# A fixed list for where the row-maximum events stand in the attention steps

## The edit

The events were dealt in proportion to a step's width plus 600, over units, and each step's share was cut in two, in front of and behind the values. Counting events in (front, behind), steps 0 to 9 had (1,1), (1,2), (1,1), (1,1), (1,1), (1,1), (2,1), (1,1), (2,0), (1,1). Now a list gives three counts a step: between the two pairs of scores, in front of the values, and behind them. The order of the events, their buffers and the number done before the first step stay. On VectorE the events behind any work of a step are those of the second and third place.

```diff
-SHARES = [width + 600 for _, _, width in HALF_STEPS]
-
-def events_until(g):
-
-    done_by = LEAD + round(PER_QUAD * (1 + sum(SHARES[0:g % NS + 1]) / sum(SHARES)))
-    return min(len(UNITS), g // NS * PER_QUAD + done_by)
+EVENTS = [(0, 1, 1), (0, 1, 1), (1, 1, 1), (0, 1, 1), (0, 1, 1), (0, 1, 1), (0, 1, 1), (0, 1, 1), (1, 1, 1), (0, 1, 1)]
 
 def events():
 
-    first = lambda u: UNITS[u][0] == "turnmax" or UNITS[u][5] == 0
-    ahead, of_step, u = [], [], 0
-
-    def upto(end):
-        nonlocal u
-        took = []
-        while u < end:
-            if first(u):
-                took.append(u)
-            u += 1 if UNITS[u][0] == "turnmax" else 2
-        return took
-
-    ahead = upto(events_until(0) - PER_QUAD // NS)
+    first = [u for u, v in enumerate(UNITS) if v[0] == "turnmax" or v[5] == 0]
+    ahead = sum(u < PER_QUAD + LEAD for u in first)
+    of_step, n = [], ahead
     for g in range(STEPS):
-        end = events_until(g)
-        of_step.append([upto((u + end + 1) // 2), upto(end)])
-    return ahead, of_step
+        ends = list(itertools.accumulate(EVENTS[g % NS], initial=n))
+        of_step.append([first[a:b] for a, b in zip(ends, ends[1:])])
+        n = ends[-1]
+    return first[:ahead], of_step
...
                     elif kind == "step":
-                        if what + 1 < STEPS:
-                            for pair in range(2):
-                                scores(what + 1, pair)
-                        for u in OF_STEP[what][0]:
-                            event(u)
-                        values(what)
-                        for u in OF_STEP[what][1]:
-                            event(u)
+                        for gap in range(3):
+                            if gap == 2:
+                                values(what)
+                            elif what + 1 < STEPS:
+                                scores(what + 1, gap)
+                            for u in OF_STEP[what][gap]:
+                                event(u)
```

More of the change, by code:

```diff
@@ L1 @@
+import itertools
 from contextlib import ExitStack
@@ L1224, in _ @@
                 for kind, what, items in SCHEDULE:
-                    parts = OF_STEP[what] if kind == "step" else [[], []]
+                    parts = OF_STEP[what] if kind == "step" else [[], [], []]
                     if kind == "pre":
@@ L1234, in _ @@
                         work(ITEMS[i])
-                    for u in parts[1]:
+                    for u in parts[1] + parts[2]:
                         event(u)
```

## The computation

```python
x = x + 0.5 * ffn(layernorm(x), w1, s1, w2, s2, w3, s3)   # 4-bit weights, hidden 1376, silu(a) * b
x = x + attention(layernorm(x), wq, wk, wv, wo)
x = x + 0.5 * ffn(layernorm(x), w1, s1, w2, s2, w3, s3)

# attention: 32 heads of 16, T = 1024, rotary positions, causal
scores = einsum('bqhd,bkhd->bhqk', xq, xk) * hd ** -0.5
scores = where(causal, scores, -1e30)
probs = softmax(scores, axis=-1)
out = einsum('bhqk,bkhd->bqhd', probs, xv) @ wo.T
```

## The kernel as it stood

| What | Value |
|---|---|
| Time, median of 3 | 1476.41 us (1475.2 to 1478.46) |
| The profiled execution | 1477.28 us, its span 1475.5 us |
| TensorE (PE) busy | 1418.6 us, 96% |
| VectorE (DVE) busy | 810.6 us, 55% |
| ScalarE (ACT) busy | 502.1 us, 34% |
| Maxima into `max_half` from `psc`, 313 of them | 655 ns each |
| Maxima into `max_half` from `fb`, 135 of them | 624 ns each |
| One full-width maximum (128x512) in the quad read | 0.68 or 0.69 us |

### Profiler output for the unedited kernel

The page is one execution under the profiler, slowest core; times in us unless marked ns, Lnnn a source line. Parts: engine busy times, 40 slices in busy tenths (PEclk is TensorE's granted clock), DMA queues, the critical chain, the costliest instruction groups (busy, mean ns, idle before and its releaser), DMA issues.

```text
span 1475.5 us, 23228 instructions
## 1 busy us (share of the span) xinstructions
PE 1418.6 (96%) x9220; PEld 999.7 (68%) x9220; DVE 810.6 (55%) x1424; ACT 502.1 (34%) x705; POOL 415.5 (28%) x490
## 2 busy tenths in 40 slices
PE   5899999999999999899999999999999999999999
PEld 4777778778877767445444445544587788888887
DVE  6764344542433375688888888887153222434222
ACT  4442230121111110566666666666521111111111
POOL 4431112753213241722323322231311121121111
PEclk9999999999999999999999999999999999999999
DMA  8337976787567575934334435532046567555753
GB/s 289 143 143 285 337 268 224 271 287 254 202 197 255 190 241 186 253 75 106 85 67 104 98 72 132 104 74 81 26 171 232 193 247 262 210 201 185 269 183 134
DMA packets 78154, 270.65 MB, mean 183 GB/s; under 512 B 14624, under 2 KB 26592, under 8 KB 56544
## 3 DMA queue, kind: packets, MB, share of 16 engines
q1 hardware_dynamic: 58848, 226.95, 44.5%
q0 software_dynamic: 9984, 25.44, 6.9%
q10 hardware_dynamic: 9216, 16.78, 3.4%
HBM read 204.11 MB, written 64.49 MB: 182 GB/s over the span
## 4 chain that ended last, share of the span: by engine, by line
PE 85%; DVE 5%; ACT 3%; DMA 2%; issue 2%; POOL 1%; ACTq 1%; SPq 0%; POOLq 0%; DVEq 0%
PE fb L1410 56%; PE po L1609 9%; PE psc L1565 7%; DVE max_half L1199 3%; PE fb L1565 2%; PE pst L1591 2%; PE fb L1591 2%; DMA slot<-slots_scratch 2%; PE fb L1531 2%; PE fb L1455 1%; PE psc L1531 1%; ACT probs L1356 1%; ACTq L1333 1%; POOL gs L977 1%; PE psc L1550 1%
## 5 line engine op out<-in xcount | busy, mean ns | idle before, releaser
L1410 PE MATMUL fb<-xh,slot 128*128 128x512 f32 (+1 forms) x1664 | 531.6, 394 | 11.2 <-DVE ub L1118 3.6
L1410 PEld LDWEIGHTS fb<-xh,slot 128*128 128x128 f32 (+1 forms) x1664 | 309.5, 186 | 84.9 <-issue 5.1
L1410 PE MATMUL fb<-xl,slot 128*128 128x512 f32 (+1 forms) x832 | 324.6, 390 | 0.0
L966 POOL TENSOR_TENSOR gs<-gb,gs 128x512 fp32r<-128x512 f32 (+1 forms) x88 | 113.5, 1290 | 530.3 <-ACT gs L1313 530.2
L1410 PE MATMUL fb<-slot,gs 128*128 128x512 f32 (+1 forms) x1020 | 242.5, 395 | 1.8 <-DMA slot<-slots_scratch 1.2
L1410 PEld LDWEIGHTS fb<-slot,gs 128*128 128x128 f32 (+1 forms) x1020 | 190.6, 189 | 46.9 <-issue 6.2
L1199 DVE TENSOR_REDUCE max_half<-psc 128x1 f32<-128x512 f32 (+3 forms) x313 | 196.9, 655 | 34.4 <-PE psc L1565 16.9
L1356 ACT ACTIVATE probs<-pst 128x1024 f32<-128x1024 f32 (+1 forms) x160 | 150.6, 941 | 152.6 <-PE pst L1531 102.2
L1288 ACT ACTIVATE th<-fb 128x512 f32<-128x512 f32 (+1 forms) x88 | 52.5, 596 | 439.4 <-PE fb L1410 434.6
L1410 PEld LDWEIGHTS fb<-xl,slot 128*128 128x128 f32 (+1 forms) x832 | 154.9, 186 | 32.7
L1118 DVE SCALAR_TENSOR_TENSOR ub<-th,fb 128x512 f32<-128x512 f32 (+1 forms) x88 | 60.4, 687 | 207.7 <-ACT th L1288 207.7
(11 more groups left out here) (109 smaller groups left out, 1636.7 us busy)
## 6 DMA issues: line engine op xcount, KB each, us to landing
slot<-slots_scratch SPq DMA_DIRECT2D x141, 1024.0 KB, 5.3
slots_scratch<-slot SPq DMA_DIRECT2D x17, 1024.0 KB, 3.9
slots_scratch<-stage SPq DMA_DIRECT2D x8, 1024.0 KB, 6.2
o_scratch<-osb POOLq DMA_DIRECT2D x32, 256.0 KB, 3.1
ks<-kh_scratch SPq DMA_DIRECT2D x44, 128.0 KB, 5.1
qs<-qh_scratch POOLq DMA_DIRECT2D x88, 64.0 KB, 2.5
v_scratch<-va SPq DMA_DIRECT2D x16, 272.0 KB, 2.4
vq<-v_scratch POOLq DMA_DIRECT2D x16, 272.0 KB, 7.2
```

What stands on the lines that cost most here:

```text
L966: nc.gpsimd.tensor_tensor(g[0:n, 1, :], gb[k % 2][0:n, :], g[0:n, 0, :].bitcast(F32), ALU.subtract).then_inc(gl_ok, 1)
L1410: last = nc.tensor.matmul(bank, w, x, start=i == 0, stop=i == len(pairs) - 1)
```

## Timing with the edit

Change in run time: -0.92%.

The kernel after took 1464.82 us, median of 7 runs (1461.54 to 1470.04), beside 1478.46 us (1475.2 to 1485.61) for the kernel before in the same sessions: a ratio of 0.9908, 95% interval 0.9885 to 0.9931, so faster by 0.7 to 1.2%. That lies 2 us under the forecast of 1467 us; the kernel before, which stood at 1476.41 us (median of 3) when the forecast was made, stands at 1478.46 us here, so the gain is 13.6 us where 10 us was forecast.

A forecast was written before the change was run, and what follows sets the result against it. With TensorE and VectorE both nearly always busy in attention, TensorE's own 11.6 us was to bound steps 5 to 9. Gains of 0.5 and 0.15 us a quad, in about 15 quads, made some 10 us: 1467 us, range 1459 to 1477.

The forecast's parts named there:

- The place and the direction: Attention stretch, step 5 to 6: three full-width events stall TensorE's matmuls; moving one to later steps makes the kernel faster, chance 0.72.
- The size of the stall: Event matmuls between the values of steps 5 and 6: stall of 0.7 us, less perhaps 0.2 us new stall, 0.5 us a quad.
- TensorE's own work as the bound: Steps 5 to 9: intervals of 12.31 us, VectorE's work about 10.7 us, bounded by TensorE's own 11.6 us.
- The event between the pairs: Behind step 2: second pair waits 0.35 us for ScalarE; an event between the pairs of scores gains 0.15 us a quad.
- The sum: Attention stretch: 0.65 us a quad in about 15 quads that still have events, some 10 us gained.
- The way to the other side: Step 8: VectorE, over 90% busy, holds up the turn before the values; 0.2 to 0.3 us a quad lost, 1480 us; slower 0.09.

## Afterwards

### Why the prediction was right, and where its terms missed

**The place and the direction: right.** The forecast was that the gain comes from one interval of the quad, that between the values of steps 5 and 6. There three full-width maximum events stood, where steps 8 and 9 had room. The main cause of the measured 0.9% is just that: this interval fell from 3.96 to 2.69 us, by 1.26 to 1.28 us in 15 of the 16 quads. With the one event moved from step 6 to step 8, and nothing put between the pairs of scores, the kernel took 1465.6 us, against 1464.82 us for the whole change and about 1478 us before.

**The mechanism: a loop of three buffers.** The score units of the events share three buffers, so each unit waits for the maximum three units back. With three events in an interval the last unit waits for the third maximum: 0.98 us of values, 0.54 us to the first maximum, 1.88 us for three maxima one after the other, 0.06 us and 0.50 us for the last matmul, 3.96 us in all. With two events the last unit waits for the first maximum only, which ends 0.69 us after it starts instead of 1.88 us, and the last matmul, with no mask behind it, takes 0.08 us less: 2.69 us in all. VectorE still holds that interval a little, as the last unit starts 0.24 us behind its companion. When the three events were kept in the interval but spread so that no two stood together, it still took 3.96 us and the kernel was not faster (1.0008, 0.9987 to 1.0029): so it is the number of maxima that counts, and not that two events stand together. The Trainium skill, "TensorE: Matmul & The Clock Gate", Part 3: Packing small matmuls — row/col tiling, says that matmuls start and end strictly in program order. The trace agrees: in the kernel before, the values of step 6 at 711.77 us start behind the last masking matmuls at 711.61 us, though their probabilities had long been there.

**The size of the stall: the term that was mis-sized.** It was put at 0.7 us, from the two matmuls that start 0.51 us apart, and 0.2 us was taken off for new stalls: 0.5 us a quad from step 5 to 9. Measured: from 12.22 to 11.16 us, 1.06 us. From the gap between two matmuls only part of the wait can be seen. The path through the interval lost two maxima, 1.19 us (1.88 to 0.69 us), and 0.08 us behind them, which is the 1.27 us by which the interval fell; VectorE's piece of 1.29 us in the chain before was the nearer measure. The event that was moved cost 0.38 us where it went, from step 8 to 9, and 0.18 us came back from step 7 to 8.

**TensorE's own work as the bound: too high.** The forecast set the four intervals from step 5 to 9 at 12.31 us before, of which 11.6 us was to be TensorE's own work and the least that could be reached, and about 10.7 us VectorE's. The trace has 12.22 us before and 11.16 us after, under that bound; part of the 12.31 us was a misread interval (2.08 us for 2.00 us). With all maxima cut to an eighth and the new list the same four intervals take 10.33 us, so TensorE's own work is no more than that. VectorE's busy time there was 9.70 us before and 9.79 us after.

**The event between the pairs: 0.15 us a quad forecast, nothing there.** At step 2 the forecast was that the second pair's scores wait 0.35 us for ScalarE and would wait less. With only the places between the pairs changed, the quad stayed at 28.27 us and the time at 1.0016 of the kernel before (0.9994 to 1.0038). The wait for ScalarE did go, but the event behind it was held by VectorE up to the same point of the interval, 2.06 us after the values of step 2 in the kernel before and 2.05 us in the kernel after. That weight load reads, first before and then after:

```profile
701.98 0.18 PEld L1565 LDWEIGHTS psc<-ks,qs 48*128 48x128 f32 x1 [0.34 <-DVE max_half L1199]
```

```profile
699.17 0.18 PEld L1551 LDWEIGHTS psc<-ks,qs 48*128 48x128 f32 x1 [0.52 <-DVE max_half L1185]
```

The wait for ScalarE turned into a longer wait for VectorE, 0.34 to 0.52 us, and nothing was gained. The like place at step 8 gave 0.09 us a quad: the quad took 27.29 us with the event moved and nothing between the pairs, and 27.20 us with the whole change.

**The sum.** 0.65 us in 15 quads, 10 us, was forecast. The traces give 1.06 us in 14 quads and 0.9 us in the next, 15.7 us, less 1.6 us for one new stall that nobody had counted: 14.1 us, where the medians of the runs differ by 13.6 us. The time came within 2 us of the forecast partly by luck: the stall term was too low by half, the term for the places between the pairs was too high, the new stall was left out, and the kernel before measured 2 us more than it had when the forecast was made.

**The way to the other side** was that VectorE, over 90% busy from step 5 to 9, would hold up the turn in front of the values of step 8. It did not happen: the interval from step 7 to 8 got shorter, 3.43 to 3.25 us, and VectorE was busy 9.79 of 11.16 us, 88%.

**The rest of the gain, and what stays open.** With maxima over an eighth of the columns, 0.21 us instead of 0.68 us, the two lists still differ by 0.57 us a quad (24.82 and 24.25 us). About half of the gain is thus the time of the maxima. Most of the rest is the trip between the engines through the ring: with the short maxima and the list of before, the last unit of the three events still starts 0.48 us behind its companion and 0.06 us behind the third maximum, and with the list of after it starts together with its companion. That a ring of more buffers would take this away was not tried.

### What to carry to other kernels

Where two engines pass work through a small ring of buffers and a third kind of work stands in between at fixed places, count the ring's items in each interval. The last item of an interval waits for the one that stands (ring size) places ahead of it: here the sixth of six waited for the third (3.96 us), and the fourth of four for the first (2.69 us). Deal the items evenly by what they cost the engine that empties the ring. Size such a stall by how much of the other engine's work leaves the path (1.19 of 1.27 us here), not by the gap between two matmuls. Most of the moved work hid where it went (1.27 us gained, 0.20 us given back), and the place within a step was worth little (0.09 us a quad) once the count was even.

### What the hardware showed beside it

In quad 13 (counted from 0) of the kernel after, the interval from step 7 to 8 took 4.89 us instead of 3.25 us. A VectorE operation with two inputs in SBUF, 0.17 to 0.18 us elsewhere, took 1.90 us beside one of GpSimd. The timeline of the kernel after:

```profile
985.25 2.35 POOL L979 TENSOR_TENSOR xl<-on,xh 128x1024 fp32r<-128x1024 f32 x1 [3.31 <-ACT xh L1282]
...
985.73 1.90 DVE L1188 TENSOR_TENSOR rowmax<-max_half 128x16 f32<-128x16 f32 x1
...
988.02 0.38 PE L1551 MATMUL fb<-ks,qs 48*128 48x256 f32 x1 [1.59 <-DVE rowmax L1185]
```

and of the kernel before, where the list put it ahead of GpSimd's:

```profile
1000.73 0.17 DVE L1202 TENSOR_TENSOR rowmax<-max_half 128x16 f32<-128x16 f32 x1
...
1001.58 2.37 POOL L993 TENSOR_TENSOR xl<-on,xh 128x1024 fp32r<-128x1024 f32 x1 [4.58 <-ACT xh L1296]
...
1002.29 0.69 DVE L1199 TENSOR_REDUCE rowmax<-psc 128x2 f32<-128x512 f32 x1 [0.72 <-PE fb L1531]
```

The slow operation ends at 987.63 us, just behind GpSimd's end at 987.60 us, so it looks kept out until that end rather than slowed. A maximum from PSUM beside the same GpSimd operation took its usual 0.69 us. The Trainium skill, "SBUF — State Buffer", Who interferes with whom, says that a VectorE instruction with two SBUF inputs contends with a GpSimd instruction that reads SBUF, the later one being blocked until the first is done, while a `tensor_reduce` on trn2 never is. The trace agrees on both in these cases. With the move of one event alone the same operation, again beside GpSimd's, took 1.91 us in that quad. It cost about 1.6 us of the 15.7 us gained.

Two maxima over 128x512 from PSUM that follow each other start 0.60 us apart (a group of two takes 1.29 us), while one alone takes 0.68 or 0.69 us.
